# Moving the add of the block-bias tile in the row-max pass from VectorE to GpSimd

## The edit

The add of `bm` and `bx2` into `bmm` is issued on GpSimd. GpSimd waits for the fourth reduction (and, in the first group of a part, for the load of `bx`). VectorE waits for the add before it takes the maximum of `bmm`, before the first reduction of the next group that uses the same `bm`, and again at the end of a part. Nothing else is moved.

```diff
--- before.py
+++ after.py
@@ -681,7 +681,7 @@
 
             state = {"ndv_ep": 0, "prev_evac": 0, "chunk_pe_end": 0,
                      "nac_la": [0, 0], "ngp_prep": [0, 0], "ndv_prep": [0, 0],
-                     "ngp_bx": [0, 0], "nac_eps": 0,
+                     "ngp_bx": [0, 0], "nac_eps": 0, "ngc_mv": [0, 0],
                      "nac_la_last": 0, "ngp_prep_last": 0,
                      "prev_exp": [0, 0], "phA_dv": 0, "phA_done_dv": [0, 0], "pO_dv": 0,
                      "nst_a": 0, "ngp_rmb": [0, 0], "prev_exp2": [0, 0], "phA_dv4": [0, 0, 0, 0], "nac_ep": 0,
@@ -767,6 +767,8 @@
                                 start=True, stop=True))
                 npe_a = r.cnt["sPE"]
                 r.wait("vector", "sPE", npe_a)
+                if kq == 0:
+                    r.wait("vector", "sGC", state["ngc_mv"][bpar])
                 nred = r.emit("vector", lambda e, kq=kq, pap=pap, bmp=bmp:
                               e.tensor_reduce(
                                   bmp[:, kq * 16:(kq + 1) * 16],
@@ -776,16 +778,22 @@
                 if sl4 >= 2:
                     state["pO_dv"] = nred
                 if kq == 3:
-                    r.emit("vector", lambda e, t=t, bmp=bmp, bpar=bpar:
-                           e.tensor_tensor(bmm[:, :], bmp[:, :],
-                                           bx2[bpar][:, t * 64:(t + 1) * 64],
-                                           ALU.add))
+                    r.wait("gpsimdc", "sDV", nred)
+                    if u == 3:
+                        r.wait("gpsimdc", "sGP", state["ngp_bx"][bpar])
+                    state["ngc_mv"][bpar] = r.emit(
+                        "gpsimdc", lambda e, t=t, bmp=bmp, bpar=bpar:
+                        e.tensor_tensor(bmm[:, :], bmp[:, :],
+                                        bx2[bpar][:, t * 64:(t + 1) * 64],
+                                        ALU.add))
+                    r.wait("vector", "sGC", state["ngc_mv"][bpar])
                     r.emit("vector", lambda e, b=b, t=t:
                            e.tensor_reduce(
                                mv_all[:, b * 16 + t:b * 16 + t + 1],
                                bmm[:, :], axis=AX.X, op=ALU.max))
                 if u == 63:
                     r.wait("vector", "sGP", state["ngp_rmb"][bpar])
+                    r.wait("vector", "sGC", state["ngc_mv"][bpar])
                     r.wait("vector", "sAC", state["nac_eps"])
                     r.emit("vector", lambda e, b=b: e.tensor_scalar(
                         epst[:, :], mv_all[:, b * 16:(b + 1) * 16],
```

## The computation

```python
low = jnp.einsum('bnd,bmd->bnm', Qh, Kh) * SCALE       # 64 x 64 block means
...
hi_mask = (norm >= thresh[:, None, None])              # chosen blocks of 32 x 32
...
hi = jnp.einsum('bnqd,bnkd->bnqk', Qs, Ks) * SCALE     # chosen blocks only
blk_rmax = hi.max(-1)
max_vals = full(-1e9).at[bidx, qblk].max(blk_rmax)     # row max over chosen blocks
...
den = hi_norm * hi_corr + low_norm * low_corr + 1e-06
```

## Where the time went without the edit

| | |
|---|---|
| time, median of 3 | 5835.15 us (5829.1 to 5836.48) |
| profiled execution | 5836.19 us, span of its slowest core 5834.6 us |
| spans of the 8 cores | 5788.7 to 5834.6 us |
| busy: TensorE / VectorE / ScalarE / GpSimd | 54% / 43% / 29% / 5% |
| chain that ended last | PE 35%, DVE 22%, DMA 16%, ACT 14%, issue 11% |

### Profiler output for the unedited kernel

How to read it: one execution, slowest core, us unless ns; L and a number is a source line. 1 busy time by engine, 2 the same in 40 slices (tenths; PEclk the granted TensorE clock), 3 DMA queues, 4 the chain that set the end, 5 groups by cost and what they waited for, 6 DMA issues and landing times.

```text
span 5834.6 us, 57371 instructions; the slowest of 8 cores (5788.7 to 5834.6 us)
## 1 busy us (share of the span) xinstructions
PE 3147.0 (54%) x11513; PEld 1106.8 (19%) x11513; DVE 2488.9 (43%) x5263; ACT 1707.0 (29%) x2627; POOL 286.8 (5%) x301
## 2 busy tenths in 40 slices
PE   1121203333333343776776776776776777677676
PEld 0021101111111111222122122122122122122122
DVE  3431213344334321752752752652642643653653
ACT  2300000000000001354354354354254245255245
POOL 0000010000000000000000000000000000000000
PEclk9965557766776776788788788688688688689688
DMA  2244002111121121011011011011010110110101
GB/s 61 62 77 89 5 3 51 43 40 42 42 51 40 47 51 31 18 27 21 17 28 21 17 28 21 17 28 20 18 28 19 19 28 10 28 22 15 23 19 22
DMA packets 516779, 181.70 MB, mean 31 GB/s; under 512 B 494282, under 2 KB 495474, under 8 KB 516274
## 3 DMA queue, kind: packets, MB, share of 16 engines
q1 hardware_dynamic: 482386, 130.46, 9.8%
q0 software_dynamic: 34080, 47.56, 4.4%
HBM read 142.23 MB, written 39.34 MB: 31 GB/s over the span
## 4 chain that ended last, share of the span: by engine, by line
PE 35%; DVE 22%; DMA 16%; ACT 14%; issue 11%; DVEq 1%; ACTq 1%; POOL 0%; SPq 0%; POOLq 0%
DVE bm L771 9%; PE pS L843 8%; ACT aT L858 7%; PE pA L762 7%; PE pO L811 6%; PE pA L516 4%; PE pA L1000 3%; DMA fW<-wT_r 3%; PE pA L1061 3%; ACT stage L939 2%; DMA fW<-wT_k 2%; DMA nb<-norm_all 2%; DVE fA L501 2%; DMA fW<-wT_v 1%; DVE bis_ge L409 1%
## 5 line engine op out<-in xcount | busy, mean ns | idle before, releaser
L771 DVE TENSOR_REDUCE bm<-pA 128x16 f32<-128x512 f32 x1728 | 1195.5, 692 | 763.9 <-PE pA L762 625.4
L858 ACT ACTIVATE aT<-pS 128x1024 bf16<-128x1024 f32 x1024 | 1047.8, 1023 | 768.3 <-PE pS L843 727.0
L762 PE MATMUL pA<-ktp,qtp 64*128 64x512 bf16 x1728 | 712.4, 423 | 399.9 <-ACT aT L858 112.7
L811 PE MATMUL pO<-aT,vtm 128*65 128x512 bf16 x2048 | 693.2, 424 | 313.3 <-ACT aT L858 312.6
L843 PE MATMUL pS<-rhsc,lhsc 128*128 128x512 bf16 x2048 | 709.4, 435 | 0.1
L516 PE MATMUL pA<-fA,fW 128*128 128x512 bf16 x1536 | 414.8, 422 | 273.5 <-DMA fW<-wT_r 68.4
L417 PE MATMUL pB<-bis_cnt,ones 128*128 128x32 f32 x116 | 35.2, 397 | 683.9 <-DVE bis_cnt L413 683.9
L811 PEld LDWEIGHTS pO<-aT,vtm 128*65 128x65 bf16 x2048 | 231.7, 121 | 647.3 <-issue 498.4
L762 PEld LDWEIGHTS pA<-ktp,qtp 64*128 64x128 bf16 x1728 | 159.1, 95 | 996.3 <-issue 992.4
L771 DVE TENSOR_REDUCE bm<-pO 128x16 f32<-128x512 f32 x320 | 221.4, 692 | 147.0 <-PE pO L762 115.6
L1061 PE MATMUL pA<-xnT,wsl_v 128*128 128x512 bf16 x512 | 177.9, 510 | 179.8 <-DMA out<-stage 130.9
(11 more groups left out here) (150 smaller groups left out, 2545.2 us busy)
## 6 DMA issues: line engine op xcount, KB each, us to landing
xtile<-x SPq DMA_DIRECT2D x64, 512.0 KB
fW<-wT_r SPq DMA_DIRECT2D x64, 256.0 KB
fW<-wT_k SPq DMA_DIRECT2D x64, 256.0 KB
fW<-wT_v SPq DMA_DIRECT2D x64, 256.0 KB
out<-stage SPq DMA_DIRECT2D x32, 512.0 KB
rhsc<-qtp POOLq DMA_DIRECT2D x32, 256.0 KB, 3.5
lhsc<-ktp POOLq DMA_DIRECT2D x32, 256.0 KB, 2.9
bx<-bsm_dram POOLq DMA_DIRECT2D x32, 256.0 KB, 7.4
```

What stands on the lines that cost most here:

```text
L762: e.matmul(pap, qtp[p0:p0 + 64, ts0 + t * 128:ts0 + (t + 1) * 128], ktp[p0:p0 + 64, ts0 + kq * 512:ts0 + (kq + 1) * 512], start=True, stop ...
L771: e.tensor_reduce(bmp[:, kq * 16:(kq + 1) * 16], pap.rearrange("p (k e) -> p k e", e=32), axis=AX.X, op=ALU.max))
L811: e.matmul(pO[0:65, sl * 512:(sl + 1) * 512], vtm[:, (sq * 16 + k) * 130 + hip * 65: (sq * 16 + k) * 130 + hip * 65 + 65], aT[bpar][:, sl ...
L858: e.activation(aT[bpar][:, :], pS[bpar][:, :], AF.Exp, scale=0.125))
```

## On the chip

Slower: a run takes 3.8% more time than it did.

| | before | after |
|---|---|---|
| time, median | 5835.15 us | 6057.0 us (6046.59 to 6069.71) |
| ratio to before | | 1.0382 (1.037 to 1.0393) |
| spans of the 8 cores | 5788.7 to 5834.6 us | 6012.7 to 6062.3 us |
| busy VectorE / GpSimd | 2488.9 / 286.8 us | 2373.1 / 451.8 us |

The kernel became slower by 3.8%, 222 us; every core shows it (211 to 264 us longer in the profiled execution). VectorE lost 116 us of work, as the change meant, and the time rose all the same.

What follows compares the result with a forecast made beforehand. It took VectorE and TensorE to pace each other where the change acts, VectorE with little slack per unit. Sum: 5835 + 100 (way over GpSimd) + 110 (adds behind loads) = 6045 us, range 5910 to 6190.

Steps and rivals of the forecast that it cites:

- Both mechanisms: VectorE's longer path over GpSimd, 100 us after slack, and adds queued behind GpSimd's loads, about 110 us paid.
- The way to GpSimd: Between add and maximum: hop, add and hop back take 0.7 us against 0.33, +0.4 us, 512 times, 205 us.
- Slack of 0.44 us a unit: VectorE's 764 us idle before 1728 reductions, 0.44 us each; let absorb half of 205 us, leaving 100 us.
- The adds behind loads: In GpSimd's queue, adds wait behind loads: 20 us a pass, 160 us in 8, about 110 us paid.
- The strongest case for the other side: Both waits lie inside VectorE's idle time, TensorE sets the pace, a fifth of 116 us saved: 5812 us; faster at 0.03.
- both waits: VectorE's wait for the sum over GpSimd, +0.4 us 512 times, and for adds behind loads, 20 us a pass.

Runs made afterwards that it cites:

- both edits: Adds on GpSimd, with loads spread out and the maximum taken two reductions later, against the kernel before: 5773.24 us, ratio 0.9858.

## Looking back

### Why the prediction was right

The cause of the slowdown: VectorE must have the sum before its next instruction, and the way over GpSimd is 0.25 us longer than the add it replaces, on average over the 512 groups (four matmuls with their reductions and one maximum each), on the path that sets the time. That is 56% of the loss, 125 us. The other 44%, 97 us, is that the adds stand in GpSimd's queue behind waits for the loads of `bx`, the block biases, to land. The two were told apart by a run in which the loads were spread out so that no add waited for one, with the adds still on GpSimd: it took 5981.84 us where the kernel before took 5853.72 us on the same chip, 2.15% more instead of 3.82%.

The profile shows the same split. The stretch from the first maximum of the first pass to that of the eighth holds seven whole passes. Busy time of each engine and granted clock in it, on core 7, before:

```profile
2317.00:5424.00 3107.00, 2215.27 (x7505) 709.56 (x7504) 1519.73 (x2961) 1349.00 (x2072) 199.96 (x168) 0.80 0.11 22
```

after:

```profile
2315.00:5621.60 3306.60, 2283.43 (x7504) 719.32 (x7504) 1418.60 (x2513) 1350.50 (x2072) 344.30 (x616) 0.77 0.10 20
```

and after, with the loads spread out:

```profile
2324.40:5546.60 3222.20, 2258.63 (x7504) 716.61 (x7504) 1417.75 (x2513) 1350.87 (x2073) 344.44 (x616) 0.78 0.11 21
```

After the stretch come its length, the busy us of TensorE, its weight loads, VectorE, ScalarE and GpSimd (with their numbers of instructions), then the granted clock. A pass takes 443.9, 472.4 and 460.3 us. So the way to GpSimd and back costs 16.4 us a pass, and 64 groups x 0.25 us are 16.0; the stuck adds cost 12.1 us. Held group by group against the run with the loads spread out, most of the 12.1 us stand in three places: 7.6 us from the last group of a pass to the first of the next, 3.9 us at the group in the middle of the first attention part, and 1.1 us two groups later (means of the seven passes, from the starts of the maxima).

- **The forecast (6045 us, slower) was met: 6057.0 us.** Both mechanisms were there. Their sizes came out right partly by luck: an added path forecast too long (0.4 us for 0.25) was offset by slack that does not exist.
- **The way to GpSimd: forecast 0.4 us a group, half of it taken up by slack, 100 us; measured 0.25 us, none taken up, 125 us.** The hop was forecast at 0.27, the add at 0.3 and the way back at 0.15 us (for the way back no row of the trace before was given); they are 0.21, 0.30 and 0.17. The larger error is in what it was set against: 0.33 us from start of the add to start of the maximum leaves out the 0.10 us gap ahead of the add, and the add's whole place on VectorE was 0.43 us.
- **Slack of 0.44 us a unit (one matmul and its reduction) was the step that failed.** The prediction divided VectorE's 764 us of idle time by 1728 reductions and let this slack absorb half of the longer way. It was an average over all reductions. Where the groups run one after another there is none beside most of the V projection and 0.21 us once in a group beside the attention steps (0.10 us of which is the usual gap). Of the 764 us, 531 stand in 114 waits of over 1 us, 338 of them in 28 of over 8 us (timeline of VectorE before, core 7). The 0.21 us is moreover a wait for a matmul that itself starts 0.46 us after a reduction, before and after, so it moves with VectorE and absorbs nothing: it was still 0.22 us after the change. The period from one group to the next grew by 0.25 us in both stretches (3.83 to 4.08 and 3.94 to 4.19 us).
- **The adds behind loads: forecast 20 us a pass, 160 us in 8 passes, of which 110 us paid; measured 97 us in all.** At the start of a pass the add came 6.1 us after its reduction ended (3265.07 to 3271.19), not 10 us; in the middle of the first part 3.8 us (2934.25 to 2938.03), not 7. The bx load held the queue 7 us as forecast (6.93 to 7.44), but the adds were wanted later: the fourth reduction of a pass ended 7.9 us after the first rmb was issued (3257.14 to 3265.07), not 4 us, since V projection matmuls stand between the units, and 5.1 us passed from the middle bx load to the next reduction that an add follows (2929.12 to 2934.25). At the start of the first part, where 3 us were forecast, nothing came: the loads fitted between two adds. So the adds were about 10 us late a pass, and these cost 12.1 us, the whole and more; the forecast had 20 us and let 13.8 be paid. Here too one error offset the other.
- **The strongest case for the other side, that both waits vanish in idle time and 5812 us result, needed slack that is not there.** Something like it does come true when the maximum is moved two reductions later: that alone took the kernel to 0.9937 of before, and with the loads spread out as well to 0.9858 (5773.24 us against 5853.72). The 116 us of adds were worth taking off VectorE; standing still for them was not. The loads spread out with the adds left on VectorE changed nothing (1.0001), so where the loads stand matters only when adds stand behind them.

The Trainium skill, page "GPSIMD Engine Reference", section "Engine selection", puts an elementwise two-input operation on GpSimd at about twice VectorE's time. Here it was 304 against 226 ns for 64 columns, 1.35 times, so on so small a tile the measured factor is below the page's; the extra 78 ns are a third of the 0.25 us, and the hops, less the gaps they replace, are the rest. The page "SBUF — State Buffer" of the Trainium skill, section "Who interferes with whom", says that a VectorE `tensor_reduce` never contends with GpSimd for the port they share. By that rule the change should leave the reductions alone, and the traces agree: with the maximum taken two reductions later the adds run beside reductions, and these take 691 to 692 ns, as before the change. (In the changed kernel itself VectorE stands still during an add, so its 692 ns do not test this.)

### What to carry to other kernels

Before moving one link of a chain to another engine, compare the link's whole place on its engine (its time and the gaps around it) with two hops and the new time, and ask what the first engine can do meanwhile; if its next instruction needs the result, nothing is off it. Move the consumer a few instructions later, with another buffer, and the same move pays. And look at what else stands in the new engine's queue: here a load that waited for the load before it held every add behind it.

### What the runs showed of the hardware

In the groups VectorE's next instruction starts 0.10 us after its last ends; GpSimd starts 0.21 us after VectorE's result (3304.22 to 3304.43) and VectorE 0.17 us after GpSimd's (3304.73 to 3304.90). A GpSimd add of 64 columns takes 0.30 us, one of 1024 columns 2.33 us.

A late add also goes with a lower TensorE clock. Windows of 5 us, with the same columns as above (the granted clock stands before the last two numbers, DMA share and GB/s), before, in the middle of the first attention part:

```profile
2883.00:2888.00 5.00, 3.69 (x14) 1.11 (x13) 3.68 (x7) 2.05 (x2) 0.00 (x0) 1.00 0.01 2
```

after, ahead of the stuck add, over it and just behind it (core 4):

```profile
2932.00:2937.00 5.00, 5.00 (x14) 1.21 (x12) 1.38 (x2) 1.71 (x3) 0.00 (x0) 0.66 0.23 44
2937.00:2942.00 5.00, 1.44 (x4) 0.33 (x4) 2.37 (x5) 0.75 (x1) 1.02 (x2) 0.78 0.08 4
2942.00:2947.00 5.00, 5.00 (x12) 1.12 (x10) 2.23 (x4) 2.05 (x2) 0.30 (x1) 0.50 0.00 0
```

and with the loads spread out, where the same add is on time (core 7):

```profile
2915.00:2920.00 5.00, 5.00 (x15) 1.32 (x13) 2.94 (x5) 1.73 (x3) 0.30 (x1) 0.66 0.23 41
2920.00:2925.00 5.00, 3.73 (x14) 1.14 (x13) 3.41 (x7) 2.73 (x3) 0.30 (x1) 1.00 0.00 0
```

Before, the clock is at its upper level (2.4 GHz) here. In the passes shown, with the adds on GpSimd, it falls at this spot, to 0.66 in the mean of the first window, whether the add is late or not; TensorE had stood idle 1.70 us for ScalarE just ahead, as it does before the change, where the clock held. What the late add changes is what follows: after it TensorE is idle 3.38 us and then runs at the lower level (1.2 GHz, 0.50), and with the loads spread out the clock is back at 1.00. Over the seven passes it was 0.80 before, 0.77 after, 0.78 with the loads spread out and 0.80 with both edits. How much of the 97 us this is, apart from the waits that bring it on, was not measured.
